# Attention scores by head in the front, kept in SBUF, in an xLSTM-style layer with a mixture of experts

**Profiler page.** How to read it: one execution, slowest core, us unless ns; L and a number is a source line. 1 busy time by engine, 2 the same in 40 slices (tenths; PEclk the granted TensorE clock), 3 DMA queues, 4 the chain that set the end, 5 groups by cost and what they waited for, 6 DMA issues and landing times. The chain is left out here.

```text
span 109.2 us, 2617 instructions; the slowest of 8 cores (107.7 to 109.2 us)
## 1 busy us (share of the span) xinstructions
PE 101.5 (93%) x841; PEld 92.8 (85%) x841; DVE 77.1 (71%) x316; ACT 61.2 (56%) x165; POOL 35.9 (33%) x82
## 2 busy tenths in 40 slices
PE   6988989998998899999999999999999999999960
PEld 6986769987555879989999889999999999999950
DVE  5756986989999757767956089697685656525752
ACT  4047366347977966549575358365736755636330
POOL 8530002200000397904028728402958502130000
PEclk9999999999999999999999999999999999999998
DMA  2689999600000000000000000000100000100011
GB/s 61 192 192 204 293 275 350 267 24 0 3 0 6 0 0 0 0 6 3 0 0 6 3 0 0 6 0 0 51 0 0 9 0 0 48 0 6 0 48 48
DMA packets 2477, 5.73 MB, mean 53 GB/s; under 512 B 352, under 2 KB 1440, under 8 KB 2208
## 3 DMA queue, kind: packets, MB, share of 16 engines
q1 hardware_dynamic: 2464, 5.57, 17.4%
HBM read 5.05 MB, written 0.52 MB: 51 GB/s over the span
## 5 line engine op out<-in xcount | busy, mean ns | idle before, releaser
L730 ACT ACTIVATE hT<-pb,prm 128x256 f32<-128x256 f32 x64 | 27.7, 469 | 18.3 <-PE pb L1760 16.5
L1774 PE MATMUL pb<-w2s,hT 128*128 128x128 f32 x252 | 33.1, 275 | 0.0
L1774 PEld LDWEIGHTS pb<-w2s,hT 128*128 128x128 f32 x252 | 30.7, 191 | 0.0
L1255 DVE SCALAR_TENSOR_TENSOR acc<-pb,wr,acc 128x128 f32<-128x128 f32 x55 | 16.7, 344 | 10.3 <-PE pb L1774 10.1
L1758 PE MATMUL pb<-xnh,w1l 128*128 128x256 f32 x64 | 21.8, 340 | 0.8 <-ACT hT L730 0.8
L1760 PE MATMUL pb<-xnh,w1h 128*128 128x256 f32 x64 | 17.9, 280 | 0.0
L1759 PE MATMUL pb<-xnl,w1h 128*128 128x256 f32 x64 | 17.9, 280 | 0.0
L1758 PEld LDWEIGHTS pb<-xnh,w1l 128*128 128x128 f32 x64 | 12.1, 190 | 2.4 <-issue 1.8
L1759 PEld LDWEIGHTS pb<-xnl,w1h 128*128 128x128 f32 x64 | 12.2, 190 | 0.3 <-issue 0.2
L1760 PEld LDWEIGHTS pb<-xnh,w1h 128*128 128x128 f32 x64 | 12.0, 188 | 0.0
L502 POOL TENSOR_SCALAR wa<-th 128x2 f32<-128x2 f32 x4 | 0.9, 227 | 29.0 <-ACT th L719 29.0
(11 more groups left out here) (222 smaller groups left out, 208.9 us busy)
## 6 DMA issues: line engine op xcount, KB each, us to landing
w1f<-in_w SPq DMA_DIRECT2D x1, 1024.0 KB, 12.2
w2s<-in_w SPq DMA_DIRECT2D x1, 1024.0 KB, 15.4
vbd<-in_ctx_v SPq DMA_DIRECT2D x1, 792.0 KB, 15.0
xs<-in_x SPq DMA_DIRECT2D x1, 384.0 KB, 5.3
gmat<-in_gens SPq DMA_DIRECT2D x1, 384.0 KB, 7.0
cT<-in_ctx_t SPq DMA_DIRECT2D x1, 384.0 KB, 8.8
out<-res SPq DMA_DIRECT2D x3, 128.0 KB, 1.7
prm<-in_params SPq DMA_DIRECT2D x1, 287.0 KB, 12.4
```

Of the source, the lines that this page charges most:

```text
L730: a.activation(hT[:, e % 2, f, :], pb[:, f, 0:T], ACT.Gelu, bias=b1[:, HF * e + f:HF * e + f + 1]).then_inc(s_h, 1)
L1255: ins = v.scalar_tensor_tensor(out=acc[:, par, c, :], in0=product, scalar=weight, in1=acc[:, par, c, :], op0=ALU.mult, op1=ALU.add)
L1774: ins = m.matmul(output_bank(t, e, c), hT[:, e % 2, f, P * c:P * c + P], w2s[:, HF * e + f, :], start=(f == 0), stop=(f == HF - 1))
```

**Timings so far.**

- time before: 111.06 us, median of 2 runs (110.37 and 111.75)
- profiled execution: 110.99 us; its span in the trace 109.2 us (cores 107.7 to 109.2)
- granted TensorE clock, mean: 0.995 to 1.0 on every core
- TensorE busy: 101.5 us, 93%
- TensorE weight loads: 92.8 us, 85%
- VectorE busy: 77.1 us, 71%
- ScalarE busy: 61.2 us, 56%
- GpSimd busy: 35.9 us, 33%
- DMA: 5.05 MB read, 0.52 MB written

**Reference program.**

```python
# attention: q = layernorm(x), k = v = ctx, by head
log_D = fg_mat + ig[..., None, :]                    # gates, causal
D = jnp.exp(log_D - max_log_D)
qk = jnp.einsum('bnsd,bntd->bnst', qh, kh) / jnp.sqrt(jnp.float32(DH))
C = qk * D
normalizer = jnp.maximum(jnp.abs(C.sum(-1, keepdims=True)), jnp.exp(-max_log_D))
h = jnp.einsum('bnst,bntd->bnsd', C / (normalizer + EPS_BACKEND), vh)
# ... head norm, x = x + h; then, on layernorm(x):
h = _gelu(jnp.einsum('bsd,edh->ebsh', xn, ew1) + eb1[:, None, None, :])
eo = jnp.einsum('ebsh,ehd->ebsd', h, ew2) + eb2[:, None, None, :]
moe_out = jnp.einsum('ebsd,bse->bsd', eo, w_dense)
for i in range(NROT):
    moe_out = moe_out @ expm(gens[i])
```

**Modification.**

- The buffer of zeros `xbd`, its clearing on VectorE and GpSimd, and the 16 copies into it are gone.
- The scores of a tile are 16 products over 32 rows (the rows of one head) and 64 columns in place of 4 over 128 rows and 256 columns. Each head writes a PSUM bank of its own (`pa` 1 and 2, `pb` 0 and 1).
- ScalarE copies the raw scores of a tile to SBUF (`sc`) in two instructions; VectorE reads them there.
- The scores of all four tiles come in the front. The four banks are shared with the matrix exponential, the exponents and the experts, which now wait for the copies.
- All 12 products of ones of `warm_on` are gone, and 8 of the 23 of `warm_up`; the 15 ahead of `scores(0)` stay.
- The lists of all four compute engines are in another order.

```diff
@@ -182,7 +182,7 @@
         enm = sb("enm", [P, TILES, NH, 2])
-        xbd = sb("xbd", [P, TILES, SEQ, NH, S])
+        sc = sb("sc", [P, TILES, C, NH, S])
         vbd = sb("vbd", [P, TILES, C, NH, 2, V1])
         ct = sb("ct", [P, 2, C, NH * S])
         den = sb("den", [P, 2 * NH])
...
@@ -526,49 +525,45 @@
                 g.memset(elm[:, :], 0.0)
                 g.memset(erm[:, :], 0.0).then_inc(s_mask_zeros, 1)
-            def empty_heads():
-                g.memset(xbd[:, TILES // 2:TILES], 0.0).then_inc(s_zeros, 1)
-
             def empty_rows():
...
@@ -603,14 +598,12 @@
                              transposed_bank(t).rearrange("d (b g s) -> d b g s", b=2, g=C), ACT.Copy
                              ).then_inc(s_xqT, 1)
-            def query_heads(t, h):
-
-                act.wait_ge(s_zeros, 1 if t < TILES // 2 else 2)
-                act.wait_ge(s_xqT, t + 1)
-                rows = slice(DH * h, DH * h + DH)
-                ins = a.activation(xbd[rows, t, :, h, :], xqT[rows, t, :].rearrange("d (n s) -> d n s", n=SEQ),
-                                   ACT.Copy)
-                ins.then_inc(s_xbd, 1)
+            def scores_out(t, pair):
+
+                act.wait_ge(s_qk, t + 1)
+                bank = pa[:, 1:3, 0:C * S] if pair == 0 else pb[:, 0:2, 0:C * S]
+                a.activation(sc[:, t, :, 2 * pair:2 * pair + 2, :], bank.rearrange("p h (g s) -> p g h s", g=C), ACT.Copy
+                             ).then_inc(s_sc, 1)
             def causal_mask():
                 act.wait_ge(s_mask, 16 * 2)
...
@@ -754,111 +747,103 @@
             a.preload_act_table_set("natural_log_exp_and_others")
             transposed(0)
-            query_heads(0, 0)
-            causal_mask()
-            query_heads(0, 1)
-            query_heads(0, 2)
-            query_heads(0, 3)
+            scores_out(0, 0)
+            scores_out(0, 1)
             gate_size(0)
             gate_exp(0)
             softplus(0)
+            query_log()
+            causal_mask()
+            query_rstd_later()
             gate_rows_of(0)
+            exp_power(0)
             exp_transposed(0)
-            query_log()
-            query_rstd_later()
-            exp_power(0)
+            least_normalizer(0)
             decay(0)
             transposed(1)
-            least_normalizer(0)
+            transposed(2)
+            exp_power(1)
             exp_transposed(1)
-            transposed(2)
-            query_heads(1, 0)
             weights_high(0)
-            exp_power(1)
             transposed(3)
+            weights_high(1)
+            scores_out(1, 0)
+            scores_out(1, 1)
             head_squares(0)
             head_log(0)
             head_rstd(0)
-            weights_high(1)
+            scores_out(2, 0)
+            scores_out(2, 1)
             gate_size(1)
             gate_exp(1)
             softplus(1)
-            query_heads(1, 1)
+            scores_out(3, 0)
+            scores_out(3, 1)
+            weights_high(2)
             norm_log(0)
             norm_rstd(0)
             gate_rows_of(1)
-            query_heads(1, 2)
-            weights_high(2)
+            weights_high(3)
+            norm_t(0)
             least_normalizer(1)
-            norm_t(0)
             gate_rows_of(2)
-            query_heads(1, 3)
-            weights_high(3)
...
@@ -1067,10 +1052,10 @@
                                 b2m[0:C * E, :].unsqueeze(2).broadcast_to([C * E, C, D1]), ALU.mult).then_inc(s_rot, 1)
             def decayed(t):
-                dve.wait_ge(s_qk, t + 1)
+                dve.wait_ge(s_sc, 2 * (t + 1))
                 dve.wait_ge(s_d, t + 1)
                 after(dve, s_pv, t - 1)
-                v.scalar_tensor_tensor(out=ct[:, t % 2].rearrange("p k n -> p (k n)"), in0=pa[:, 1, :],
+                v.scalar_tensor_tensor(out=ct[:, t % 2].rearrange("p k n -> p (k n)"), in0=sc[:, t].rearrange("p k h s -> p (k h s)"),
                                        scalar=QK_SCALE, in1=dm[:, t, :], op0=ALU.mult, op1=ALU.mult).then_inc(s_ct, 1)
             def head_products():
@@ -1305,58 +1290,53 @@
             def start_rows():
                 v.memset(warm[:, :], 1.0).then_inc(s_warm, 1)
-            def empty_heads():
-                v.memset(xbd[:, 0:TILES // 2], 0.0).then_inc(s_zeros, 1)
-
             start_rows()
-            empty_heads()
             query_stats(0)
-            gate_weights()
             query_moments(0)
...
-            query_moments(2)
             query_moments(1)
-            series_term(2, 1)
-            series_term(1, 1)
             log_gates(0)
+            query_variance(1)
             gate_sums(0)
-            query_variance(1)
             gate_values(0)
             gate_peaks(0)
-            least_rows(0)
             decay_rows(0)
             query_norm(1)
+            least_rows(0)
+            chunk_picks(1)
             query_norm(2)
             query_norm(3)
             decayed(0)
...
+            gate_values(1)
             norm_variance(0)
-            gate_values(1)
             gate_peaks(1)
             least_rows(1)
             norm_apply(0)
             decay_rows(1)
+            series_term(1, 2)
+            weights_low(0)
             weights_low(1)
-            series_term(1, 2)
-            half_gate_bias()
-            norm_low(0)
+            series_term(1, 3)
             weights_low(2)
             logits_out(0)
             first_peak(0)
-            series_term(1, 3)
+            decayed(1)
+            norm_low(0)
             first_keys(0)
+            exp_join(1)
             first_rank(0)
+            weights_low(3)
...
@@ -1580,6 +1561,7 @@
             def causal(t):
                 pe.wait_ge(s_causal, 1)
+                pe.wait_ge(s_sc, 1)
                 if t > 0:
                     pe.wait_ge(s_xqT, TILES)
                 if t == 2:
@@ -1598,16 +1580,20 @@
             def scores(t):
-                pe.wait_ge(s_xbd, NH * (t + 1))
+                pe.wait_ge(s_xqT, t + 1)
                 pe.wait_ge(s_c[batch_of(t)], 16)
-                after(pe, s_ct, t)
-                after(pe, s_abp, 1 if t == 1 else t - 1)
+                after(pe, s_sc, 2 * t)
+                if t > 0:
+                    pe.wait_ge(s_d, 1)
+                    pe.wait_ge(s_exp_t, 2)
+                    pe.wait_ge(s_exp_u, 2)
                 for g in range(C):
                     for b in range(2):
-                        ins = m.matmul(pa[S * b:S * b + S, 1, 256 * g:256 * g + 256],
-                                       cT[:, t, P * g + S * b:P * g + S * b + S],
-                                       xbd[:, t, 2 * g + b, :, :].rearrange("d h s -> d (h s)"),
-                                       start=True, stop=True)
+                        for h in range(NH):
+                            bank = pa[S * b:S * b + S, 1 + h] if h < NH // 2 else pb[S * b:S * b + S, h - NH // 2]
+                            rows, cols = slice(DH * h, DH * h + DH), slice(P * g + S * b, P * g + S * b + S)
+                            ins = m.matmul(bank[:, S * g:S * g + S], cT[rows, t, cols], xqT[rows, t, cols],
+                                           start=True, stop=True)
                 ins.then_inc(s_qk, 1)
             def values(t):
@@ -1626,6 +1612,7 @@
             def exp_powers(r):
                 pe.wait_ge(s_gens, 16)
+                pe.wait_ge(s_sc, 2)
                 m.matmul(pb[:, 0, P * r:P * r + P], gat[:, r, :], ga[:, r, :], start=True, stop=True)
                 m.matmul(pb[:, 1, P * r:P * r + P], ga[:, r, :], gat[:, r, :], start=True, stop=True
                          ).then_inc(s_exp_ps, 1)
@@ -1646,6 +1633,7 @@
                 else:
                     pe.wait_ge(s_exp_t, 3)
                 pe.wait_ge(s_d, 1)
+                pe.wait_ge(s_sc, 2 * TILES)
                 m.matmul(pa[:, 2, P * r:P * r + P], um[:, 0, r, :], poly[:, 2, r, :] if i == 1 else tm[:, 1, r, :],
                          start=True, stop=True).then_inc(s_exp_ps, 1)
@@ -1687,12 +1675,6 @@
                 for _ in range(products):
                     m.matmul(pb[:, 3, 0:P], warm[:, :], warm[:, :], start=True, stop=True)
-            def warm_on(products):
-
-                pe.wait_ge(s_ct, 1)
-                for _ in range(products):
-                    m.matmul(pa[:, 1, 0:P], warm[:, :], warm[:, :], start=True, stop=True)
...
@@ -1730,7 +1712,7 @@
             def logits(u):
                 pe.wait_ge(s_xn, u + 1)
-                pe.wait_ge(s_ct, 1 if u == 0 else min(u + 2, TILES))
+                pe.wait_ge(s_sc, 2 * TILES)
                 after(pe, s_abp, u)
                 for c in range(C):
                     ins = m.matmul(pa[:, 1, (D + E) * c:(D + E) * (c + 1)], xn[:, u % 2, P * c:P * c + P], wabg[:, :],
@@ -1751,8 +1733,7 @@
                 if t == 0 and f == 0:
                     pe.wait_ge(s_w1l, e + 1)
                     if e == 0:
-                        pe.wait_ge(s_exp_t, 2)
```

(256 more changed lines are left out.)

28 lines of the change are left out of this document (13 added, 15 removed).

**Effect.** Change in run time: -1.1%.

The changed kernel takes 109.34 us (median of 11 runs, 108.89 to 110.03) against 110.41 us for the kernel before in the same comparison (median of 10, 110.31 to 111.75). The ratio is 0.9886 with a 95% interval of 0.9855 to 0.9917: 1.1% faster, about 1.3 us. The forecast was 108.9 us within 106.8 to 111.4.

What follows compares the result with a forecast made beforehand. TensorE was taken to bound the kernel from about 36 us, a chain over all engines the front; -2.0 us in the dense part and 0 in the front took 111.1 to about 108.9 us, 80% between 106.8 and 111.4.

Steps and rivals of the forecast that it cites:

- A gain of over 2%: Whole kernel: the case faster by over 2%, given a chance of 0.47.
- a change within 2%: Whole kernel: the case of a time within 2% of the kernel before, given a chance of 0.43.
- The dense part: From about 36 us, TensorE-bound: moving the score groups of tiles 2 and 3 away, 1.02 us each, wins 2.0 us.
- The price of the new scores: Front, 18 to 27 us: a tile's 32 small records take about 1.8 us, unless products on different rows overlap.
- the step of the value products: TensorE: products of the values, 66 columns wide with 64 columns of weights, take 0.97 us for 16 records.
- The delay of 1 us: Front: tile 2's new score group, right ahead of the second batch's gate rows, delays them by about 1 us.
- The ones taken as free to remove: Front, 18 to 27 us: ones that go held TensorE for 4.1 us, set against three new score groups.
- The front as a whole: Up to the gelu: up to 1.0 us won without tile 1's scores, about 1 us lost; 0, from -1.5 to +1.5.
- The warned way to a slower kernel: Front: shared banks chain scores, copies and gate rows, experts start over 4 us later; about 113.5 us; slower by over 2%: 0.10.

**Why the prediction was right, and which of its terms were not.**

The kernel became 1.1% faster (ratio 0.9886, interval 0.9855 to 0.9917), inside the range of 106.8 to 111.4 us and in the forecast direction, at 109.3 us where 108.9 us was the likeliest. The main cause of the outcome is two effects. The stretch from the load of the GELU table to the last write, which TensorE bounds, became 1.74 us shorter on the mean core (72.63 to 70.89 us), because two groups of score products left it. The front up to that load brought nothing on top. Its new order could have ended about 1.5 us earlier, but the products of ones are gone, and the granted clock now falls to half in it. On the mean core that left the front where it was, and on the slowest core about 0.5 us later.

**The closeness of the time is in part luck.** The sum took 2.0 us from 111.1 us, which gives 109.1 us and not the 108.9 us stated. The 111.1 us came from two runs; the kernel before took 110.41 us in the comparison. The forecast gain was 2.0 to 2.2 us, the measured one about 1.3 us. A gain of over 2% was held a little likelier than a change within 2%, and within 2% it came out.

**The dense part: right in mechanism, a little too large.** The prediction took the two score groups among the experts of tiles 0 and 1 as 1.02 us each, 2.0 us in all, since TensorE is busy there all the time. The stretch behind the table load became 1.74 us shorter. Of the difference, 0.19 us is a new wait of TensorE ahead of the products of the matrix exponential, at 40.91 us on core 3. With two such groups put back in those places, each held TensorE for 1.0 us, the same stretch took 2.44 us more on every core, and the time rose by 2.6 us (1.9 to 3.3 us), so TensorE does set the time there.

**The price of the new scores: wrong by a factor of four.** The prediction took a tile's 32 small records as 1.8 us, by the step of the value products, and left the overlap of products on different rows as an exception. In the trace after, a tile's group takes 0.41 us at the full clock, from its first start to the next product. The delay of 1 us that the prediction set against the front's gain was not there: VectorE took up the gate products of the second batch at 21.30 us, against 21.62 us on the same core before.

**The ones taken as free to remove: the step that failed.** Of the 20 products of ones that go, the prediction counted 12, with 4.1 us, and only as room for the new work; what the clock would do without them stood nowhere in it. They held the clock. In the changed kernel no core of any compared run has a mean clock above 0.968, against 0.99 or more on all cores of the kernel before. With the same 20 products taken out of the kernel before, and nothing else changed, the clock fell too, at about 22 us and on some cores already between 10 and 16 us, and the kernel became 2.1% slower (1.6 to 2.7%). So the ones were worth 2.3 us in the old order.

**The front as a whole: 0 was forecast, and its two terms were both wrong.** The forecast was 1.0 us won in the scores leaving the place ahead of tile 3's exponents, and 1.0 us lost to the new scores. In the profiled executions the table load starts at 33.03 us on the mean core before and at 32.61 us after, and on the slowest core at 33.98 and 34.18 us. Over all compared runs only the spans are known: with the stretch behind the load taken as in the traces, the front of the mean core is unchanged and that of the slowest core 0.5 us longer (an estimate: 108.8 to 107.55 us of span, 1.74 us of it from behind the load). What the two real terms are worth shows where some cores keep the clock. With 16 products of ones put back into the changed kernel, the load starts at 31.4 to 31.7 us on the three cores that kept the full clock, 1.5 us ahead of the mean core of the kernel before, and at 33.2 and 33.5 us on the two that lost it at 21 us. So the new order wins 1.5 us at the full clock. In the profiled execution of the changed kernel the load starts 1.1 us later than that on the mean core and 2.7 us later on the slowest, and that is what the half clock takes back (an estimate, as the 16 ones are not in it). Between two cores of the changed kernel the same shows: where the clock came back before 28 us, the table load began at 31.90 us, and where it came back after 31 us, at 34.18 us. That gain and loss cancelled on the mean core, as the forecast's did, is luck.

**Why the mean core is not the time.** In the changed kernel the core spans go from 105.3 to 107.7 us, in the kernel before from 107.1 to 109.2 us around 108.2 us. The mean core became 1.7 us faster (106.5 against 108.2 us), the slowest core of a run only 1.25 us (107.55 against 108.8 us). How long the half clock lasts differs from core to core, and the time is that of the core on which it lasts longest: in eight of ten runs the slowest core has a mean clock of about 0.93, some 15 us at the half clock (an estimate from clock and span), where the fastest cores, at 0.968, had 7 us.

**The warned way to a slower kernel** was a chain over the shared banks with TensorE idle behind it. The idle time came (1.74 us ahead of the normalizers at 25.60 us in the trace after), but without effect by itself: that wait is for VectorE, which reached the same point 0.2 us earlier than on the same core before (25.32 against 25.51 us). It was the clock during and behind it that cost.

What is not settled: no kernel was found that keeps the clock up on all cores and leaves the chain of the gate rows alone. Which of the 20 products of ones matter was not separated, nor whether the new order makes the clock fall more easily. With 16 ones put back, a core fell in each run and the ratio was 0.9925; with 18, six of them among the gate products, fewer cores fell, but the cores at the full clock ended 1.0 us later (106.1 against 105.1 us), for a ratio of 0.9968. That about 107.6 us is in reach if no core falls (up to 105.8 us of span at the full clock, and some 1.8 us from the slowest span to the time) is argued from the cores and was not run.

**What to carry to other kernels.**

Before filler products are removed, or work is swapped for them, read the granted clock of the stretch and ask which products behind it lie on the path: here 20 products whose results nobody reads were worth 2.3 us. To see what each part of a change is worth, cut every core's span at one instruction that all kernels share: the stretch behind the table load was equal to within 0.13 us on all cores, and the front was not, so the two effects came apart. One more such cut, at the last write, keeps a slow write from being taken for a slow front. Filler belongs where its engine would wait anyway: ahead of the chain of the gate rows, four more such products made the cores at the full clock 1.0 us slower. And small products on distinct rows of the array are to be priced by an overlapped pair, not by the step of products that use all rows.

**What the runs showed of the hardware.**

- A busy TensorE is no guard of the clock. On core 3 of the changed kernel PE is busy in every microsecond from 14 to 21 us, and the clock still falls just after 21 us; what stands ahead of it, from 17.8 us on, are a small score group, 12 gate products of 8 columns each, and the start of the next score group. In the kernel before 6 products of ones stood among the same gate products, and the clock held; but with 6 ones there in the changed kernel it still fell on some cores. The Trainium skill, "TensorE: Matmul & The Clock Gate", Part 1, says that the throttled state is the default and activity releases it. The traces agree that far: the clock came back to 1.00 at 28 us on core 5, with TensorE busy all the time from 26 us on (2.00 of 2.00 us), and without the ones it fell to 0.50 in every core of the profiled execution. They add that PE busy in the profile did not suffice to hold it.
- The same program, on the same chip in the same execution, keeps the clock on some cores and loses it on others (1.000 on core 4, 0.963 on core 7, with 16 ones put back), and the load of the GELU table starts at 31.65 us on the one and at 33.19 us on the other. A change at this edge can move the slowest core less than the mean core: 1.25 against 1.7 us here.
- The last write of the result took 0.98 us on every core in four of the six profiled executions, and 0.98 to 1.89 us in the two with ones put back into the changed kernel. A difference of two spans of up to 0.9 us can come from it alone.
- Sixteen 32-row products of 64 columns (32 records) take 0.41 us in all at the full clock, 4 products of 128 rows and 256 columns with the same result 1.02 us.
